# Moving one product of the edge pass a slot earlier, reordering TensorE and VectorE, and replacing four small VectorE operations

## What was changed

On TensorE the product of the rescale (`ps_rho`) moves from the start of the slot that sums the group to the slot before, between `pick_destination_logits` and `sums(3)`; it contracts over one partition instead of 128. `sums(0)` comes before the product `ends`, `sums(1)` before `links`, and the turn of the source logits comes after `sums(3)` and no more before it. On VectorE the adds and the rescale come before `tile_chain`, the first messages after it, and `add(1)` and `add(2)` each move ahead of the block that they followed. Four operations of a slot leave VectorE: the copy of the gather's indices (GpSimd reads them in place; its loop is now unrolled, 440 gathers a pass), the copy of the last link (the scan has one more step), the adding of the penalty `far` (a second matmul into the same product), and the multiplication by `goes_on` (a scale of ScalarE's exponential). Passes of one head without edge term also read the source logits straight from the gathered rows.

```diff
@@ -336,13 +337,18 @@
             v.drain()
 
             dve.wait_ge(s_chain, 16)
-            v.tensor_copy(sb["chain_pen"][:, 0, :], chain_rows[:, 0, :])
-
-            v.tensor_copy(sb["chain_pen"][:, 1, :].rearrange("p (g s) -> p g s", s=GROUP),
+            v.memset(sb["chain_pen"][:, :, :], 0.0)
+            v.drain()
+            by_group = sb["chain_pen"][:, :, :].rearrange("p d (g s) -> p d g s", s=GROUP + 1)
+            v.tensor_copy(by_group[:, 0, :, 1:], chain_rows[:, 0, :].rearrange("p (g s) -> p g s", s=GROUP))
+            v.tensor_copy(by_group[:, 1, :, 0:GROUP],
                           chain_rows[:, 1, :].rearrange("p (g s) -> p g s", s=GROUP)[:, :, ::-1])
             v.tensor_scalar(goes[:, :], goes[:, :], -1.0, 1.0, ALU.mult, ALU.add)
             v.drain()
-            v.tensor_scalar(sb["goes_on"][:, :], goes[:, :], sb["ident"][:, 0:1], None, ALU.mult)
+            v.tensor_copy(first_row[:, :], sb["ident"][:, 0:1].to_broadcast([P, P]))
+            v.drain().then_inc(s_goes, 1)
+            dve.wait_ge(s_turned, 6)
+            v.tensor_copy(sb["goes_on"][:, :], psum[0][:, 0:GROUPS])
             v.drain().then_inc(s_dve, 1)
 
         @blk.tensor
...
@@ -361,6 +367,10 @@
                         mm = nc.tensor.transpose(psum[n][:, at:at + P], rows[:, k, j * P:(j + 1) * P],
                                                  sb["ident"][:, :])
                 mm.then_inc(s_turned, 1)
+
+            pe.wait_ge(s_goes, 1)
+            nc.tensor.matmul(psum[0][:, 0:GROUPS], first_row[:, :], goes[:, :], start=True, stop=True).then_inc(
+                s_turned, 1)
 
 
 def make_onehots(nc, st, io, sb):
...
@@ -908,6 +918,7 @@
     GE = GROUP * P
     R8 = H * GROUP
     EL_COLUMNS = P if R8 > 32 else R8
+    copied = L.edge_term or H > 1
     wide = CW > 512
     ring = MAX_RING
     sum_bufs = 2 if wide else 4
...
@@ -918,20 +929,19 @@
             return c.enter_context(nc.sbuf_tensor(f"e{n}_{name}", shape, dt))
 
         rows = [tmp(f"rows{r}", [P, GROUP, CW]) for r in range(ring)]
-        idx = tmp("idx", [P, ring, GROUP], I32)
         bytes_in = tmp("bytes_in", [P, 2, GE], U8)
         onehot = tmp("onehot", [P, 2, GROUP, P])
         onehot_T = tmp("onehot_T", [P, GROUP, P], BF16)
         er_parts = tmp("er_parts", [P, BLOCKS * H, 3], BF16)
         er_rest = tmp("er_rest", [P, BLOCKS * H])
         er_edge = tmp("er_edge", [P, 2, H, GROUP])
-        el = tmp("el", [P, 2, EL_COLUMNS])
+        el = tmp("el", [P, 2, EL_COLUMNS]) if copied else None
         pens = tmp("pens", [MAX_HEADS * GROUP, 2, 4, P], BF16)
         seg = tmp("seg", [MAX_HEADS * GROUP, P])
         top = tmp("top", [MAX_HEADS * GROUP, P])
-        ends = tmp("ends", [MAX_HEADS * GROUP, 2, GROUP])
+        ends = tmp("ends", [MAX_HEADS * GROUP, 2 * GROUP + 2])
+        two_ends = ends[0:R8, :].rearrange("p (d s) -> p d s", d=2)[:, :, 0:GROUP]
         links = tmp("links", [MAX_HEADS, P])
-        near = tmp("near", [MAX_HEADS * GROUP, 2, GROUP])
         bound = tmp("bound", [MAX_HEADS * GROUP, 2])
         logit = tmp("logit", [P, 2 * R8 + H])
         diff = tmp("diff", [P, R8])
...
@@ -948,13 +958,13 @@
         ps_er = ps_er_all[:, 0:GROUP * 3 * H].rearrange("p (s h c) -> p s h c", h=H, c=3)
         ps_top = ps_chain[:, 0:R8]
         ps_carry = ps_chain[:, R8:R8 + H]
-        ps_ends_all = ps_chain[:, 128:128 + 2 * GROUP]
+        ps_ends_all = ps_chain[:, 128:128 + 2 * GROUP + 1]
         ps_ends = ps_ends_all[0:H, :]
         ps_links_all = ps_chain[:, 160:160 + 2 * GROUP]
         ps_links = ps_links_all[0:R8, :]
         ps_rho = ps_rho_all[:, 0:H]
-        of_tile, far, of_head = (sb["pick"][0:R8, 0:GROUP], sb["pick"][0:R8, GROUP:2 * GROUP],
-                                 sb["pick"][0:R8, 2 * GROUP:2 * GROUP + P])
+        of_tile, far, of_head = (sb["pick"][0:R8, 0:GROUP], sb["pick"][0:R8, GROUP:3 * GROUP],
+                                 sb["pick"][0:R8, 3 * GROUP:3 * GROUP + P])
         blk = c.enter_context(nc.Block())
 
         def by_tile(ap):
...
@@ -987,31 +997,23 @@
 
         @blk.gpsimd
         def _(pool):
-            def slot(c):
-                if not c.within(0):
-                    return
-                g, r = c.no, c.r
-                pool.wait_ge(*st["idx_ready"].at(g + 1))
+            for g in range(GROUPS):
+                r = g % ring
                 for s in range(GROUP):
                     if s % UNIT == 0:
-                        if c.at_least(ring):
+                        if g >= ring:
 
                             pool.wait_ge(*st["summed"].at(GROUP_UNITS * (g - ring) + s // UNIT + 1))
                         pool.sem_inc(st["gathering"].sem, 1)
+                    step = g * GROUP + s
                     nc.gpsimd.indirect_dma_start(
                         out=rows[r][:, s, 0:L.row], out_offset=None, in_=io[f"rows{n}"][:, :],
-                        in_offset=bass.IndirectOffsetOnAxis(ap=idx[:, r, s:s + 1], axis=0)).then_inc(
+                        in_offset=bass.IndirectOffsetOnAxis(ap=sb["src_of"][:, step:step + 1], axis=0)).then_inc(
                             st[f"rows{r}"].sem, 16)
-
-            slots_of_pass(slot, pool, ring)
 
         @blk.vector
         def _(dve):
             v = nc.vector
-
-            def indices(g, r):
-                v.tensor_copy(idx[:, r, :], sb["src_of"][:, bass.ds(g * GROUP, GROUP)]).then_inc(
-                    st["idx_ready"].sem, 1)
 
             def split_er():
 
...
@@ -1025,16 +1027,14 @@
                 v.drain().then_inc(st["er_parts"].sem, 1)
 
             def source_logits(c, ahead):
+
                 g, p, r = c.no + ahead, (c.p + ahead) % 2, (c.r + ahead) % ring
                 dve.wait_ge(*st[f"rows{r}"].at(16 * GROUP * (c.turn(ahead) + 1)))
                 if L.edge_term:
-                    v.tensor_tensor(el[:, p, 0:R8], rows[r][:, :, F], sb["edge_term"][:, bass.ds(g * GROUP, GROUP)],
+                    v.tensor_tensor(el[:, p, :], rows[r][:, :, F], sb["edge_term"][:, bass.ds(g * GROUP, GROUP)],
                                     ALU.add).then_inc(st["el"].sem, 1)
                 else:
-                    v.tensor_copy(by_tile(el[:, p, 0:R8]), rows[r][:, :, F:F + H]).then_inc(
-                        st["el"].sem, 1)
-
-                indices(g + ring, r)
+                    v.tensor_copy(by_tile(el[:, p, 0:R8]), rows[r][:, :, F:F + H]).then_inc(st["el"].sem, 1)
 
             def destination_logits(c):
                 dve.wait_ge(*st["er_ps"].at(c.no + 1))
...
@@ -1050,7 +1050,7 @@
                 v.drain()
                 v.tensor_tensor_scan(seg[0:R8, ::-1], pens[0:R8, p, 1, ::-1], ps_el[:, ::-1], LOW, ALU.add, ALU.max)
                 v.drain()
-                v.tensor_tensor(ends[0:R8, :, :], of_tile.unsqueeze(1).to_broadcast([R8, 2, GROUP]),
+                v.tensor_tensor(two_ends, of_tile.unsqueeze(1).to_broadcast([R8, 2, GROUP]),
                                 seg[0:R8, 0:P:P - 1].unsqueeze(2).to_broadcast([R8, 2, GROUP]), ALU.mult).then_inc(
                                     st["ends_sb"].sem, 1)
 
...
@@ -1058,22 +1058,19 @@
 
                 g = c.no
                 dve.wait_ge(*st["ends_ps"].at(g + 1))
-                v.tensor_copy(links[0:H, 0:1], links[0:H, GROUP:GROUP + 1])
-                v.tensor_tensor_scan(links[0:H, 2 * GROUP:GROUP:-1], sb["chain_pen"][0:H, 1, bass.ds(g * GROUP, GROUP)],
+                at = g * (GROUP + 1)
+                v.tensor_tensor_scan(links[0:H, 2 * GROUP:GROUP:-1], sb["chain_pen"][0:H, 1, bass.ds(at, GROUP)],
                                      ps_ends[:, GROUP - 1::-1], LOW, ALU.add, ALU.max)
-                v.drain()
-                v.tensor_tensor_scan(links[0:H, 1:GROUP + 1], sb["chain_pen"][0:H, 0, bass.ds(g * GROUP, GROUP)],
-                                     ps_ends[:, GROUP:2 * GROUP], links[0:H, 0:1], ALU.add, ALU.max).then_inc(
-                                         st["links_sb"].sem, 1)
+
+                v.tensor_tensor_scan(links[0:H, 0:GROUP + 1], sb["chain_pen"][0:H, 0, bass.ds(at, GROUP + 1)],
+                                     ps_ends[:, GROUP:2 * GROUP + 1], links[0:H, GROUP:GROUP + 1], ALU.add,
+                                     ALU.max).then_inc(st["links_sb"].sem, 1)
 
             def group_maxima(c):
 
                 p = c.p
                 dve.wait_ge(*st["links_ps"].at(c.no + 1))
-                v.tensor_tensor(near[0:R8, :, :], ps_links.rearrange("p (d s) -> p d s", s=GROUP),
-                                far.unsqueeze(1).to_broadcast([R8, 2, GROUP]), ALU.add)
-                v.drain()
-                v.tensor_reduce(bound[0:R8, :], near[0:R8, :, :], AX_X, ALU.max)
+                v.tensor_reduce(bound[0:R8, :], ps_links.rearrange("p (d s) -> p d s", s=GROUP), AX_X, ALU.max)
                 v.drain()
                 v.scalar_tensor_tensor(seg[0:R8, :], pens[0:R8, p, 2, :], bound[0:R8, 0:1], seg[0:R8, :],
                                        ALU.add, ALU.max)
```

(105 more changed lines are left out.)

## What the kernel has to compute

```python
feat = (x @ W).reshape(n, heads, depth)
al_s = jnp.einsum('nhd,hd->nh', feat, a_src)
al_d = jnp.einsum('nhd,hd->nh', feat, a_dst)
logits = leaky_relu(al_s[src] + al_d[dst], slope)
m = segment_max(logits, dst)
e = jnp.exp(logits - m[dst])
denom = segment_sum(e, dst)
out = segment_sum(feat[src] * (e / denom[dst])[:, :, None], dst)
```

## The kernel as it stood

| what | value |
| --- | --- |
| time, median of 3 (lowest, highest) | 4689.84 us (4681.87, 4704.35) |
| the profiled execution, its span | 4708.27 us, 4706.1 us |
| busy: TensorE, VectorE, ScalarE, GpSimd | 3528.5, 3112.1, 2500.7, 2699.0 us |
| granted TensorE clock, mean | 0.763 |
| gathers on GpSimd (L1001) | 2640 in 2582.7 us busy |
| matmuls of the sums (L1222) | 7040 in 2501.1 us busy |

### One profiled run, no edit

The page is one execution under the profiler, slowest core; times in us unless marked ns, Lnnn a source line. Parts: engine busy times, 40 slices in busy tenths (PEclk is TensorE's granted clock), DMA queues, the critical chain, the costliest instruction groups (busy, mean ns, idle before and its releaser), DMA issues. The chain is left out here.

```text
span 4706.1 us, 81013 instructions
## 1 busy us (share of the span) xinstructions
PE 3528.5 (75%) x14500; PEld 2663.4 (57%) x14501; DVE 3112.1 (66%) x10779; ACT 2500.7 (53%) x7448; POOL 2699.0 (57%) x2900
## 2 busy tenths in 40 slices
PE   0058788658888887788875888865888886588884
PEld 0045556436666666566654666643666665466663
DVE  7757777777777776555554555566777777655556
ACT  0047766437777776555543555533666664355553
POOL 0057777446665650777754777734666661377772
PEclk9977777778887888666678666677888888766666
DMA  4554444346666661444436444446666663444444
GB/s 173 156 148 121 120 118 120 95 158 183 174 168 170 171 171 50 119 117 117 116 100 176 116 116 116 117 129 190 182 182 182 179 177 101 103 116 115 117 116 132
DMA packets 330822, 650.07 MB, mean 138 GB/s; under 512 B 70969, under 2 KB 199322, under 8 KB 330202
## 3 DMA queue, kind: packets, MB, share of 16 engines
q0 software_dynamic: 155168, 467.51, 36.6%
q1 hardware_dynamic: 165344, 172.72, 12.3%
q10 hardware_dynamic: 10202, 8.69, 0.5%
HBM read 590.86 MB, written 57.78 MB: 138 GB/s over the span
## 5 line engine op out<-in xcount | busy, mean ns | idle before, releaser
L1001 POOL DMA_INDIRECT e_rows<-dram_rows_table,e_idx x2640 | 2582.7, 978 | 1399.7 <-issue 724.9
L1222 PE MATMUL e_ps_sum<-e_rows,e_onehot 128*128 128x260 f32 (+3 forms) x7040 | 2501.1, 512 | 1.4 <-DVE acc L1134 0.9
L1222 PEld LDWEIGHTS e_ps_sum<-e_rows,e_onehot 128*128 128x128 f32 x7040 | 1660.9, 250 | 343.9 <-issue 8.6
L1296 ACT ACTIVATE e_rows<-e_rows 128x64 f32<-128x64 f32 (+3 forms) x5500 | 1611.2, 378 | 0.2
L1134 DVE TENSOR_TENSOR acc<-acc,e_ps_sum 128x520 f32 (+3 forms) x1320 | 677.9, 514 | 334.7 <-issue 175.4
L1269 ACT ACTIVATE e_onehot_T<-onehot_nodes 128x1024 bf16 (+1 forms) x330 | 348.3, 1055 | 596.7 <-PE e_ps_er L1200 566.3
L1191 PE MATMUL e_ps_el<-ident,e_el 128*8 128x128 f32 (+2 forms) x330 | 99.4, 301 | 620.8 <-DVE e_el L1034 518.6
L1281 ACT ACTIVATE e_rho<-e_ps_rho 128x1 f32<-128x1 f32 (+2 forms) x330 | 57.2, 173 | 902.1 <-PE e_ps_rho L1235 901.9
L1191 PEld LDWEIGHTS e_ps_el<-ident,e_el 128*8 128x8 f32 (+2 forms) x330 | 35.1, 106 | 643.5 <-issue 643.5
L1115 DVE TENSOR_TENSOR e_rows<-e_rows 128x512 f32<-128x512 f32 (+1 forms) x660 | 347.6, 564 | 0.0
L864 PE MATMUL n_ps_hT<-ident,n_h 128*128 128x128 f32 x400 | 79.7, 304 | 356.2 <-DVE n_h L582 289.4
(11 more groups left out here) (156 smaller groups left out, 3713.8 us busy)
## 6 DMA issues: line engine op xcount, KB each, us to landing
e_rows<-dram_rows_table,e_idx POOLq DMA_INDIRECT x2640
e_bytes_in<-dram_onehot SPq DMA_DIRECT2D x330, 128.0 KB
e_pens<-dram_pen SPq DMA_DIRECT2D x1265, 8.0 KB
dst_bcast<-dram_dst_local SPq DMA_DIRECT2D x55, 256.0 KB, 3.8
ea_in<-in_edge_attr SPq DMA_DIRECT2D x4, 3136.0 KB, 11.0
dram_rows_table<-n_tb SPq DMA_DIRECT2D x75, 128.5 KB, 2.7
dram_x_mid<-n_x_out SPq DMA_DIRECT2D x75, 128.0 KB, 2.2
n_in_x<-dram_x_mid SPq DMA_DIRECT2D x75, 128.0 KB, 2.5
```

The source lines that it names most:

```text
L1001: nc.gpsimd.indirect_dma_start(out=rows[r][:, s, 0:L.row], out_offset=None, in_=io[f"rows{n}"][:, :], in_offset=bass.IndirectOffsetOnAxis( ...
L1222: mm = nc.tensor.matmul(ps_sum[k % sum_bufs][:, 512 * h:512 * h + HALF], onehot[:, q, s, :], rows[r][:, s, HALF * h:HALF * (h + 1)], start ...
L1296: m = nc.scalar.activation(R[:, s, h * D:(h + 1) * D], R[:, s, h * D:(h + 1) * D], ACT.Copy, scale=R[:, s, F + h:F + h + 1])
```

## Measured

The kernel now needs 4.4% less time.

The changed kernel takes 4493.92 us (median, 4477.96 to 4495.61) against 4695.74 us of the kernel before on the same chip: a ratio of 0.956, 95% interval 0.954 to 0.959. That is 4.4% or about 200 us less, 60 us more than was forecast, inside the range.

The account below looks back on a forecast made before the run. TensorE's wait for VectorE's copy was taken to hold wide slots, with VectorE the next bound; 94 us (wide), 27 (first pass) and 25 (narrow), less a few for preparation, give about 140 us, 3%: 4550 us, range 4460 to 4640.

Parts of the forecast that it names:

- Which move frees the wide slots: Wide slots: TensorE stands 1.6 us until VectorE has copied the source logits; with the turn behind sums(3) it works through that.
- The later turn was feared to make VectorE's loop the longer one: Wide slots: the turn waits for sums(3), VectorE idles, slot grows 0.5 us, about 4745 us; slower was given 0.06.
- the step that failed: Wide slots: 0.9 us of the 1.6 us wait expected back; summed as 110 slots x 0.85 us = 94 us.
- What bounds the slot now: Wide slots: VectorE's busy 9.4 us plus its drains become the next bound, as its next maxima start later.
- The first pass: First narrow pass, most VectorE work of the narrow ones: slot from 10.9 to about 10.4 us, 55 x 0.5 = 27 us.
- The narrow passes: Narrow slots of 10.2 us, 9.9 us of them GpSimd's own: little to gain, 165 x 0.15 us = 25 us.

## Review

### Why the prediction was right in direction and short in size

**Which move frees the wide slots: right.** It was said that TensorE stood about 1.6 us a slot until VectorE had copied the source logits, and that putting the turn behind the last sums gives time back. In the unchanged kernel with only this move made, the time fell from 4688 to 4497 us, 190 of the 200 us of the whole change. The later turn was feared to make VectorE's loop the longer one; in that kernel it did not.

**How much, and by what: the step that failed.** The prediction took TensorE to work through the time of the pause, and expected 0.9 us of the 1.6 back in a wide slot; its sum took 0.85 us, 94 us for 110 slots. Measured were 180 us, 1.9 us a slot in the first wide pass (13.20 to 11.34 us) and 1.4 in the other (12.47 to 11.05). What it left out is the clock. Before the change the granted clock was 0.81 and 0.86 of full speed in the wide passes, after it 1.00. The sums' busy time in 500 us of the first wide pass was 369.4 us for 1173 matmuls before, 356.8 us for 1408 after: for the 32 of a slot 10.1 and 8.1 us, though the change asks no fewer columns of them.

How a slot of the first wide pass divides, in us, from the window of 1100 to 1600 us of each kernel (the slot is 500 / gathers in it x 8, so it differs a little from the mean of the pass; the pause is the longest wait of TensorE in the window):

| kernel | slot | TensorE busy | idle | longest pause | clock |
| --- | --- | --- | --- | --- | --- |
| before | 13.6 | 11.9 | 1.7 | 1.8 | 0.81 |
| before, only the turn moved | 11.4 | 9.6 | 1.8 | 1.2 | 1.00 |
| changed | 11.4 | 10.3 | 1.1 | 1.9 | 1.00 |
| changed, the turn put back | 13.2 | 11.4 | 1.8 | 1.8 | 0.89 |
| the same, with four useless matmuls in the pause | 11.9 | 10.1 and 1.2 useless | 0.7 | 0.8 | 0.98 |

Of the 2.2 us that a slot of this window lost by the change, 1.6 us are shorter busy time and only 0.6 us less idling. With the turn alone moved, the whole gain is shorter busy time: TensorE idles about as long as before, but in pieces of up to 1.2 us where one pause of 1.7 us stood. In the changed kernel one pause of 1.9 us is left in the window, the others are shorter.

That the pause cost through the clock is shown by the last two rows: 4586 us with the turn put back, 4494 us with four useless matmuls in its pause. 91 us came back with no work moved, as the first wide pass's clock went from 0.89 to 0.98 and the mean of the sums' matmuls from 448 to 402 ns. The Trainium skill, "TensorE: Matmul & The Clock Gate", in Part 1 under "What's actually happening", says that the low level is the default and that activity releases the throttle. This pair of runs agrees, with 0.89 and 0.98. The share of time in which TensorE is busy doesn't tell the clock, though: it was 84% at 1.00 with the turn alone moved, 88% at 0.81 before, and 91% at 0.60 with half of the sums' matmuls left out. Which property of the pauses decides, their length or where they lie, no run separated.

**What bounds the slot now: wrong.** VectorE was named as the next bound. It is GpSimd. In the first wide pass of the changed kernel the gathers are busy 490.8 us, and 439 times 0.30 us stand between them: together 622.5 us, the whole length of the pass. In the other they make 605.1 of 606.2 us. With half of the wide passes' sums left out the kernel takes 4492.5 us, the same, but its clock fell to 0.60, so TensorE's busy time hardly fell and the equal time alone would prove little. The Trainium skill, "DMA: Bandwidth & Descriptors", in its section "SWDGE vs HWDGE vs iDMA", says that for a DMA issued from GpSimd a core of that engine computes the descriptors in software. No run here looked inside a gather, but its median of 0.946 or 0.947 us on GpSimd is the same in narrow rows and in wide ones.

VectorE is in this bound all the same, by the look of the trace. The gathers of the two wide passes take 1.12 and 1.08 us on average, those of the third pass 0.95 us, because some of the former last up to 2.04 us. Of the 75 us that the 440 gathers of the first wide pass take beyond 0.944 us each, 65 us fall to the 164 gathers during which VectorE multiplied rows by their weights. In the third pass, a narrow one, VectorE makes no such product, and the 440 gathers take 1.7 us beyond 0.944 us each. In the kernel before with the turn alone moved it is 68 of 75 us in the first wide pass. The two coincide in time; that one causes the other is not shown, as no run took these products from VectorE.

**The first pass: wrong.** 0.5 us a slot, 27 us, was expected, from a slot of 10.9 us and much VectorE work. Its slot is 10.65 us before and after: GpSimd was its bound already, as 443.8 us of gathers and 439 times 0.30 us make 575.5 of its 584.2 us. The 10.9 us came of a window of 480 us that held a time without gathers; the first and last gather of the pass, 584.2 us apart, give the slot. The 27 us that this pass did not give hid a part of the 86 us by which the wide passes gave more than was forecast, and that is luck.

**The narrow passes: right.** 0.15 us a slot, 25 us, was expected, and 31 us came: from about 10.2 to 10.0 us a slot, the gathers' own pace. Four small operations put back on VectorE cost 21 us in all, 19 of them there, and nothing in the wide passes.

**The rest of the change is worth little.** With the product of the rescale put back to the start of the slot the kernel takes 4477 us, no more than the changed one, though ScalarE waits 1.2 us a slot for it again. In the second wide pass the turn put back cost only 9 us once the other parts of the change were in: its pause was 1.1 us there and its clock 0.92, and the gathers still set the slot. Which of the other parts does that was not separated.

So the main cause: the turn of the source logits no longer stands, waiting, in front of the last sums. The pause of 1.7 us a slot breaks up into shorter ones, the clock in the wide passes goes from 0.81 and 0.86 to 1.00, the sums run faster, and the slots fall until the gathers bound them.

### What to carry to other kernels

Price a pause of TensorE twice: by its length, and by the granted clock of the stretch around it; a few idle matmuls in the pause tell how large the second part is. A low clock is a reserve only where the other engines wait for TensorE, as GpSimd did for the sums in the wide passes before. In 300 us of the third pass, a narrow one, the clock was 0.70 in the changed kernel and 0.80 with the turn put back, and the pass took 549.9 and 552.1 us. Then look for the engine whose own pace bounds the loop once the pause is gone, by the sum of its instructions and the fixed spacing between them over a whole pass, since that caps the gain. Take a slot's length from the first and last instruction of a pass, not from a window that may hold its edge. And when work is left out to test a bound, look at the clock of that run too.

### What the runs showed of the hardware

- Pauses of 1.8 us in slots of 13 us, with TensorE busy 86% of the time, kept the clock at 0.89 on average; 1.16 us of useless matmuls in each pause brought it to 0.98. With the turn alone moved in the kernel before, TensorE was busy only 84% of 500 us, its pauses at most 1.2 us, and the clock 1.00.
- With half of the sums left out the mean clock was 0.60, close to the lower level, 1.2 GHz, with TensorE busy 91% of the time; a matmul of the sums took 620 ns there and 396 ns at 1.00.
- A gather's time on GpSimd has a median of 0.946 or 0.947 us in the passes; the longest takes 2.04 us in the first wide pass and 1.20 us in the third pass, where VectorE multiplies no rows. In the timeline of the changed kernel the long one lies under two of VectorE's products from SBUF to SBUF (start us, us); whether they are its cause was not tried:

```profile
1255.07 1.26 DVE L1111 TENSOR_TENSOR e_rows<-e_rows 128x512 f32<-128x512 f32 x2
1255.13 2.04 POOL L1009 DMA_INDIRECT e_rows<-dram_rows_table,src_of  x1 [0.30 <-issue]
```
